# Reordered engine programs, contiguous weight pieces and a shorter last variance in a fused transformer block

### Which function is being tuned?

```python
x = x + attn(layernorm(x), w_qkv, w_out)
x = x + ffn(layernorm(x), ...)

def attn(x, w_qkv, w_out):
    q, k, v = split(einsum('bse,ehd->bshd', x, w_qkv), 3, axis=-1)
    logits = einsum('bqhd,bkhd->bhqk', q, k) / sqrt(64)
    probs = softmax(where(tril, logits, neg), axis=-1)
    out = einsum('bhqk,bkhd->bqhd', probs, v)
    return einsum('bshd,hde->bse', out, w_out)

def ffn(x, ln1_g, ln1_b, w1, b1, ln2_g, ln2_b, w2, b2):
    h = layer_norm(x, ln1_g, ln1_b)
    h = einsum('bsd,hd->bsh', h, ternary_quant(w1)) + b1
    h = layer_norm(gelu(h), ln2_g, ln2_b)
    return einsum('bsh,dh->bsd', h, ternary_quant(w2)) + b2
```

### Which lines change?

It moves calls within the lists of ScalarE, VectorE, GpSimd and TensorE. The host lays each piece of w_qkv out as one contiguous block, and the DMA reads it so. The copy of a step's transposes for two key tiles becomes one copy of 512 columns. The last layer norm's variance takes two operations in a row rather than three, for which a second extra column of gT holds -1. Two of the warming matmuls move from before the transposes of x to behind them. The core of the diff:

```diff
 CORES = 8
+W_PIECES = ((0, 1), (1, 2), (2, 4), (4, 8))
...
         V_STEPS = [(0, 0), (1, 0), (0, 1), (1, 1)]
-        WARM = (6, 4, 2)
+        WARM = (6, 2, 4)
...
             for n, (a, z) in enumerate(W_PIECES):
-                sp.dma_start(w_sb[:, a:z], w_qkv[:, a:z]).then_inc(w_loaded[n], 16)
+                piece = w_qkv[a * P * 3 * PD:z * P * 3 * PD].rearrange("(p r) -> p r", p=P)
+                sp.dma_start(w_sb[:, a:z].rearrange("p n c d -> p (n c d)"), piece).then_inc(w_loaded[n], 16)
...
             nc.gpsimd.memset(ones[:], 1.0)
-            nc.gpsimd.memset(gT[:], 1.0).then_inc(zeroed, 1)
+            nc.gpsimd.memset(gT[:, :, :, P:P + 1], 1.0)
+            nc.gpsimd.memset(gT[:, :, :, P + 1:], -1.0).then_inc(zeroed, 1)
...
             k_low(2)
-            join_qk(0)
             k_low(3)
             normalise(0)
             normalise(1)
             v_low(1)
+            join_qk(0)
             join_qk(1)
             join_qk(2)
             join_qk(3)
             normalise(2)
+            normalise(3)
             join_qk(4)
-            normalise(3)
+            normalise(4)
+            normalise(5)
             join_qk(5)
             join_qk(6)
...
                     return
-                for kt in range(keys(s) // P):
-                    cols = slice(2 * kt * P, 2 * (kt + 1) * P)
-                    nc.scalar.copy(probsT[:, s, cols], ps_T[s][:, cols]).then_inc(probsT_ready, 1)
+                cols = slice(0, 2 * keys(s))
+                nc.scalar.copy(probsT[:, s, cols], ps_T[s][:, cols]).then_inc(probsT_ready, keys(s) // P)
...
-            for n in range(2):
-                for c in range(2):
-                    w_high(n, c)
-            qk_high(0)
+            w_high(0, 0)
+            w_high(0, 1)
+            w_high(1, 0)
+            w_high(1, 1)
             w_high(2, 0)
             w_high(2, 1)
+            qk_high(0)
             qk_high(1)
             v_high(0)
+            exponential(0, 0)
             qk_high(2)
             w_high(3, 0)
             w_high(3, 1)
             qk_high(3)
-            exponential(0, 0)
             exponential(0, 1)
+            v_copy(0)
             exponential(1, 0)
             exponential(1, 1)
+            weight_sum(0)
             v_high(1)
-            weight_sum(0)
-            v_copy(0)
             probsT_copy(0)
             qk_high(4)
+            qk_high(5)
+            weight_sum(1)
+            exponential(2, 0)
             probsT_copy(1)
-            qk_high(5)
-            exponential(2, 0)
             exponential(2, 1)
+            qk_high(6)
             exponential(3, 0)
             exponential(3, 1)
-            weight_sum(1)
...
                                         ALU.subtract, ALU.mult).then_inc(x_normed, 1)
-            q_low(0)
-            for j in range(QT):
+            def xT_high(j):
+
                 dve.wait_ge(xT_made, j + 1)
                 nc.vector.tensor_copy(xT_hi[:, j * P:(j + 1) * P], ps_xT[j]).then_inc(xT_half, 1)
-            for j in range(QT):
+
+            def xT_low(j):
+
                 dve.wait_ge(xT_half, j + 1)
                 nc.vector.tensor_tensor(xT_lo[:, j * P:(j + 1) * P], ps_xT[j], xT_hi[:, j * P:(j + 1) * P].bitcast(F32),
                                         ALU.subtract).then_inc(xT_ready, 1)
-            q_low(1)
...
                 dve.wait_ge(gram_made, HC * (f + 1))
-                sums = ps_gram[f][:, P:P + 1]
-                nc.vector.tensor_scalar(sum_sq[:, f:f + 1], sums, sums, -LN_EPS * HID * HID, ALU.mult, ALU.add)
-                nc.vector.tensor_tensor_reduce(out=diagonal[:, f], in0=ps_gram[f][:, 0:P], in1=ident[:], scale=1.0,
-                                               scalar=0.0, op0=ALU.mult, op1=ALU.add,
-                                               accum_out=sq_sum[:, f:f + 1]).then_inc(sq_ready, 1)
+                nc.vector.tensor_scalar(sum_sq[:, f:f + 1], ps_gram[f][:, P:P + 1], ps_gram[f][:, P + 1:P + 2],
+                                        LN_EPS * HID * HID, ALU.mult, ALU.add).then_inc(sq_ready, 1)
                 dve.wait_ge(sq_ready, f + 1)
-                nc.vector.scalar_tensor_tensor(out=var3[:, f:f + 1], in0=sq_sum[:, f:f + 1], scalar=float(HID),
-                                               in1=sum_sq[:, f:f + 1], op0=ALU.mult,
-                                               op1=ALU.subtract).then_inc(var3_ready, 1)
-                nc.vector.tensor_scalar(neg_mean[:, f:f + 1], sums, -1.0 / HID, None, ALU.mult).then_inc(mean_ready, 1)
+                nc.vector.tensor_tensor_reduce(out=diagonal[:, f], in0=ps_gram[f][:, 0:P], in1=ident[:], scale=float(HID),
+                                               scalar=sum_sq[:, f:f + 1], op0=ALU.mult, op1=ALU.add,
+                                               accum_out=var3[:, f:f + 1]).then_inc(var3_ready, 1)
+                nc.vector.tensor_scalar(neg_mean[:, f:f + 1], ps_gram[f][:, P + 1:P + 2], 1.0 / HID, None,
+                                        ALU.mult).then_inc(mean_ready, 1)
...
+            xT_high(0)
+            q_low(0)
+            xT_high(1)
+            xT_low(0)
+            xT_low(1)
+            q_low(1)
+            q_low(2)
             qk_low(0)
-            q_low(2)
-            dve.wait_ge(consts, 2)
             qk_low(1)
             mask_and_max(0)
             v_low(0)
+            mask_and_max(1)
+            q_low(3)
             qk_low(2)
-            q_low(3)
-            mask_and_max(1)
+            qk_low(3)
             invert(0)
-            qk_low(3)
             invert(1)
             v_copy(1)
             mask_and_max(2)
-            mask_and_max(3)
             qk_low(4)
             qk_low(5)
-            out_copies(0)
+            mask_and_max(3)
+            v_copy(2)
             invert(2)
-            v_copy(2)
             mask_and_max(4)
             invert(3)
+            qk_low(6)
             mask_and_max(5)
-            qk_low(6)
+            out_copies(0)
             qk_low(7)
             invert(4)
+            invert(5)
             v_copy(3)
             mask_and_max(6)
-            invert(5)
             mask_and_max(7)
             mask_and_max(8)
             mask_and_max(9)
...
             ln3(0)
             subtract_mean(0)
+            ln3(1)
             output(0)
-            ln3(1)
...
             project_qk(2)
+            scores(1)
             project_qk(3)
-            scores(1)
             project_v(0)
             project_v(1)
-            project_qk(4)
             scores(2)
             scores(3)
+            project_qk(4)
             transpose_probs(0)
             project_qk(5)
+            weigh_values(0)
             transpose_probs(1)
-            weigh_values(0)
-            weigh_values(1)
             project_v(2)
+            project_qk(6)
             scores(4)
             scores(5)
-            project_qk(6)
+            weigh_values(1)
             project_qk(7)
+            project_v(3)
             transpose_probs(2)
-            project_v(3)
...
             gram(0, (0, 1, 2))
-            gram(0, (3,))
             transpose_h(1)
             down(0, range(HC))
             up(1, range(HC))
+            gram(0, (3,))
...
+    pairs = w_qkv.reshape(E, H // 2, 2, 3, D).transpose(0, 1, 3, 2, 4).reshape(E, H // 2, 3, 2 * D)
     shared = {
-        "w_qkv": w_qkv.reshape(E, H // 2, 2, 3, D).transpose(0, 1, 3, 2, 4).reshape(E, H // 2, 3, 2 * D),
+        "w_qkv": np.concatenate([pairs[:, a:z].reshape(-1) for a, z in W_PIECES]),
```

More of the change, by code:

```diff
@@ L33, in build_block @@
     S, E = x.shape
-    _, PAIRS, _, PD = w_qkv.shape
+    PAIRS, PD = w_out.shape[1], w_out.shape[0]
     D = PD // 2
@@ L57, in build_block @@
     out_tiles = out.rearrange("(q p) e -> p q e", p=P)
-    W_PIECES = ((0, 1), (1, 2), (2, 4), (4, 8))
     with ExitStack() as ctx:
@@ L119, in build_block @@
         sum_sq = sb("sum_sq", [P, QT])
-        sq_sum = sb("sq_sum", [P, QT])
         diagonal = sb("diagonal", [P, QT, P])
@@ L329, in _ @@
             normalise(2)
+            normalise(3)
             join_qk(4)
-            normalise(3)
+            normalise(4)
+            normalise(5)
             join_qk(5)
             join_qk(6)
-            join_qk(7)
-            normalise(4)
-            normalise(5)
             normalise(6)
             normalise(7)
+            join_qk(7)
             normalise(8)
@@ L423, in _ @@
             qk_high(3)
-            exponential(0, 0)
             exponential(0, 1)
+            v_copy(0)
             exponential(1, 0)
             exponential(1, 1)
+            weight_sum(0)
             v_high(1)
-            weight_sum(0)
-            v_copy(0)
             probsT_copy(0)
             qk_high(4)
+            qk_high(5)
+            weight_sum(1)
+            exponential(2, 0)
             probsT_copy(1)
-            qk_high(5)
-            exponential(2, 0)
             exponential(2, 1)
+            qk_high(6)
             exponential(3, 0)
```

(40 more changed lines are left out.)

### What does the profiler show before the change?

The page is one execution under the profiler, slowest core; times in us unless marked ns, Lnnn a source line. Parts: engine busy times, 40 slices in busy tenths (PEclk is TensorE's granted clock), DMA queues, the critical chain, the costliest instruction groups (busy, mean ns, idle before and its releaser), DMA issues.

```text
span 53.2 us, 1267 instructions; the slowest of 8 cores (51.8 to 53.2 us)
## 1 busy us (share of the span) xinstructions
PE 47.3 (89%) x414; PEld 41.1 (77%) x414; DVE 35.7 (67%) x159; ACT 34.9 (66%) x118; POOL 29.4 (55%) x45
## 2 busy tenths in 40 slices
PE   0999996999669999999999999999999999999800
PEld 0999995877358766897988987888778799999600
DVE  0063468793958769959997799984699704885540
ACT  4502329546999999999999989997910964017000
POOL 4925331900679997999994979359540704004210
PEclk9999999999999999999999999999999999999999
DMA  0495799994100000000000000000000000000101
GB/s 0 117 190 121 191 340 324 313 298 158 72 3 0 0 18 0 6 0 0 0 0 0 12 0 0 0 0 0 0 0 0 0 12 0 0 0 0 49 0 49
DMA packets 1573, 3.02 MB, mean 57 GB/s; under 512 B 160, under 2 KB 1056, under 8 KB 1568
## 3 DMA queue, kind: packets, MB, share of 16 engines
q1 hardware_dynamic: 1568, 2.96, 19.3%
HBM read 2.83 MB, written 0.13 MB: 56 GB/s over the span
## 4 chain that ended last, share of the span: by engine, by line
PE 66%; DMA 18%; SPq 3%; POOL 2%; ACT 2%; DVE 1%; issue 1%; DVEq 0%
DMA w_sb<-w_qkv 18%; PE bank L837 13%; PE bank L822 12%; PE bank L806 9%; PE bank L858 8%; PE bank L888 4%; PE bank L894 4%; PE bank L903 3%; PE bank L871 3%; SPq L246 2%; PE bank L776 2%; POOL w_lo L277 2%; ACT w_hi L358 2%; PE bank L778 2%; PE bank L777 2%; PE bank L786 1%
## 5 line engine op out<-in xcount | busy, mean ns | idle before, releaser
L292 POOL TENSOR_TENSOR probs<-probs,inv_total 128x512 f32<-128x512 f32 (+1 forms) x15 | 13.5, 913 | 3.3 <-DVE inv_total L540 3.2
L386 ACT ACTIVATE probs<-probs,neg_max 128x256 f32<-128x256 f32 (+1 forms) x32 | 14.4, 460 | 0.0
L533 DVE CUSTOM_DVE_ANT_0 probs<-bank,mask 128x256 f32<-128x256 f32 (+1 forms) x32 | 9.7, 351 | 0.9 <-PE bank L806 0.8
L822 PE MATMUL bank<-ident,probs 128*128 128x128 f32 x48 | 7.6, 280 | 0.0
L837 PE MATMUL bank<-probsT,v_sb 128*64 128x128 f32 x96 | 7.3, 282 | 0.1
L398 ACT COPY probsT<-bank 128x256 f32<-128x256 f32 x18 | 5.7, 384 | 2.6 <-PE bank L822 2.6
L909 PE MATMUL bank<-ident 128*128 128x128 f32 x24 | 5.3, 406 | 1.4 <-POOL ident L260 1.4
L277 POOL TENSOR_TENSOR w_lo<-w_sb,w_hi 128x128 fp32r<-128x128 f32 (+2 forms) x4 | 2.9, 732 | 6.6 <-ACT w_hi L358 6.6
L386 ACT ACTIVATION_READ_ACCUMULATOR probs<-probs,neg_max 128x1 f32 x32 | 6.5, 202 | 0.0
L837 PEld LDWEIGHTS bank<-probsT,v_sb 128*64 128x64 f32 x96 | 5.2, 136 | 1.5 <-issue 0.9
L358 ACT ACTIVATE w_hi<-w_sb 128x128 fp32r<-128x128 f32 (+2 forms) x8 | 2.9, 412 | 5.1 <-DMA w_sb<-w_qkv 5.1
(11 more groups left out here) (103 smaller groups left out, 100.2 us busy)
## 6 DMA issues: line engine op xcount, KB each, us to landing
w_sb<-w_qkv SPq DMA_DIRECT2D x1, 768.0 KB, 9.8
wo_sb<-w_out SPq DMA_DIRECT2D x1, 512.0 KB, 10.6
wf_sb<-w_ffn SPq DMA_DIRECT2D x1, 512.0 KB, 11.4
w_sb<-w_qkv SPq DMA_DIRECT2D x2, 192.0 KB, 4.1
w_sb<-w_qkv SPq DMA_DIRECT2D x1, 384.0 KB, 5.8
x_sb<-x SPq DMA_DIRECT2D x1, 128.0 KB, 2.2
out<-y SPq DMA_DIRECT2D x2, 64.0 KB, 1.6
col_sb<-columns SPq DMA_DIRECT2D x1, 71.0 KB, 10.9
```

Of the source, the lines that this page charges most:

```text
L292: nc.gpsimd.tensor_tensor(p_, p_, inv_total[:, s].unsqueeze(2).to_broadcast([P, 2, keys(s)]), ALU.mult).then_inc(probs_ready, 1)
L386: nc.scalar.activation(p_, p_, ACT.Exp, bias=neg_max[:, s, h:h + 1], scale=-1.0, accum_out=total[:, s, h:h + 1]).then_inc(exp_done, 1)
L533: nc.vector.tensor_tensor_reduce(out=probs[:, s, h, 0:k], in0=ps_score[s][h], in1=mask[:, 2 * P - k:], scale=1.0, scalar=MASKED, op0=ALU.a ...
L822: last = nc.tensor.transpose(ps_T[s][:, o:o + P], probs[:, s, h, kt * P:(kt + 1) * P], ident[:])
```

### How long did it take before?

| | before |
|---|---|
| median of 3 runs | 55.1 us (55.03 to 55.41) |
| profiled execution, its own time | 55.13 us |
| its span on the slowest core | 53.2 us (cores 51.8 to 53.2) |
| TensorE matmul busy | 47.3 us, 89% of the span |
| VectorE, ScalarE, GpSimd busy | 35.7, 34.9, 29.4 us |
| granted TensorE clock, mean of the cores | 0.994 to 1.000 |
| w_qkv pieces, issue to landing | 4.1, 4.1 (median of two), 5.8, 9.8 us |

### What was expected?

TensorE was taken to bound the kernel, almost without a break from 15.05 to 50.29 us. Terms 0.45 + 0.1 + 0.15 - 0.1 = 0.6 us took 55.1 to 54.5 us, 8 times in 10 between 53.4 and 55.5 us.

### Faster or slower?

The changed kernel takes 56.96 us (median of 4 runs, 56.5 to 57.11), the kernel before 55.12 us beside it: a ratio of 1.033, 95% interval 1.025 to 1.040.

The account below looks back on a forecast made before the run.

Parts of the forecast that it names:

- the strongest way to the other side: TensorE at scores(2) and scores(3) waits for VectorE's low parts behind q_low(3), about 1 us: 55.9 us; slower by over 1%: 0.14.
- the sum: Whole kernel: 0.45 + 0.1 + 0.15 - 0.1 = 0.6 us won, from 55.1 to 54.5 us.
- gain of 0.45 us from filled idle time: TensorE between 13 and 15 us: two score calls ahead of project_qk(4) win half of 0.88 us idle time.
- forecast gain of 0.6 us: Whole kernel: the net of all terms, from 55.1 to 54.5 us.
- single copy of a step's transposes: ScalarE: one copy for two frees it, but TensorE is as full there; counted as 0.1 us won.
- forecast for the end: Moving gram(0, (3,)) fills the stall in which gram(1) waits for gelu, 0.15 us won; the variance wins nothing.
- shorter variance: Last layer norm: worth nothing, as the last output also waits for centred, which waits for down(1).
- warming calls: TensorE, after the transposes: four instead of two calls cost about 0.1 us.
- layout: Transfer of w_qkv's pieces: little expected, as the last piece shares the queues with w_out and w_ffn.

### Why was the prediction wrong?

The prediction was 54.5 us, faster by 0.6 us; the kernel became slower by 3.3%, at 56.96 us, outside its range of 53.4 to 55.5 us.

The main cause: three calls were moved to where they hold up the first matmuls behind the projections. On ScalarE the split of the third weight piece (w_high(2, ...)) now precedes the rounding of the first projection (qk_high(0)); on VectorE q_low(2), of the same piece, precedes qk_low(0); on TensorE scores(1), which waits for the first mask, precedes project_qk(3). TensorE's wait for its first scores grew from at most 0.4 us to between 0.7 and 2.7 us over the eight cores, and on many cores (13 of 32 core executions) the granted clock then fell from 1.00 to 0.50 for a while, which left a mean of about 0.97. With those three calls put back, and all else left as changed, the kernel took 1.002 of the time before (0.998 to 1.006). The first two calls were only put back together; with them alone put back, 3 of 32 core executions still fell and three of four runs took 55.66 to 56.19 us.

The loss has two parts, and the trace of the profiled execution tells them apart. The first scores began at 9.78 to 11.08 us on the eight cores, where they had begun at 8.94 to 9.19 us: that is mostly the wait. From there to the first transposes of the probabilities the three cores that kept their clock took 6.36 us each, and the five that fell 7.73 to 7.79 us: 1.4 us, the price of the lower clock. From those transposes to the start of the last output all eight took 34.0 us. Between the slowest core before (span 53.2 us) and after (55.2 us) the first scores came 2.05 us later (11.08 against 9.03), the stretch to the transposes took 0.31 us more (7.79 against 7.48, as that core had idled there before) and the rest 0.32 us less (34.03 against 34.35), 2.04 us in all. Over all four runs the mean span was 53.05 us on cores that kept their clock, 54.67 us on those that fell, and about 52.2 us in the kernel before; the 1.6 us between the first two hold some waiting too, as the cores that fell had waited 1.6 to 2.7 us in the profiled execution and the others 0.7 to 1.7 us. The time is that of the slowest of eight cores, and in each of the four runs two to five cores fell. With the idle time filled by eight unused matmuls no core execution of 32 fell, and the ratio, from two runs of four, was 1.017 and not 1.033, while the first scores came no sooner.

The Trainium skill, in "TensorE: Matmul & The Clock Gate", section "HAM oscillation — how this bites in real kernels", describes a kernel whose TensorE waits for a transfer between bursts of matmuls and starts the next burst at the lower clock. The trace here agrees in part: a core that had waited 2.6 us for a weight piece fell to 0.50, but later, as it resumed at 1.00 at 11.08 us and was at 0.50 from 13 to 16 us.

Step by step:

- The loss that was named as the strongest way to the other side had the right kind, an in-order engine's new wait for a weight piece, but the wrong place: scores(2) and scores(3) behind the fourth piece, priced at about 1 us. In the changed kernel neither waited for it on any core. Once the three calls were put back scores(2) did wait there, 0.5 us on seven cores and 0.9 us on one; this is that line on core 6:

```profile
PE bank L812 <- DVE qk_lo L525: 0.5, 1, 0.5
```

- The step that failed: the sum held nothing for new waits ahead of 13 us, since the new order was followed only around 13 to 15 us, where the trace of before showed idle time, and not call by call from the first scores on, where qk_high(0) and q_low(2) stood in the same diff. The wait there measured 0.7 to 2.7 us.
- The clock was in no term of the sum. The profile before showed 1.00 in every stretch, and it was taken for given. There TensorE had been busy from 6.9 us on with no wait over 0.5 us, and the change lengthened the first of its waits there.
- The gain of 0.45 us from filled idle time was read from one core. On the profiled core the last piece took 9.8 us to land, and TensorE idled 0.88 us between 13 and 15 us; on the seven others it landed after 8.2 to 8.9 us, and TensorE was busy for 1.81 or 1.82 us of these 2. The same stretch of the kernel before, on core 0:

```profile
13.00:15.00 2.00, 1.82 (x12) 1.36 (x12) 1.56 (x8) 2.00 (x9) 2.00 (x2) 1.00 0.04 14
```

  The order had little to fill there. Nor did the forecast gain of 0.6 us show once the three calls were put back: 1.002 (0.998 to 1.006) leaves 0.1 us of it at most. From the first scores to the first transposes of the probabilities TensorE then took 6.87 to 8.07 us, where it had taken 6.48 to 7.48 us.
- The single copy of a step's transposes was counted as 0.1 us, and no gain is shown to be its own: from the first transposes of the probabilities to the start of the last output it is 34.1 to 34.4 us on the cores before and 34.0 us after, with 0.12 us from the end (the next point) and all other moves of that stretch in it.
- The forecast for the end was near. Moving the last part of the first variance product (gram(0, (3,))) was counted as 0.15 us; from the start of gram(0) to the start of the last output it is 5.48 or 5.49 us on every core before and 5.36 or 5.37 us after, so 0.12 us was won. The shorter variance was counted as nothing, and from its first operation to the inverse root on GpSimd it took 0.70 us on the slowest core before and 0.69 us on the slowest after. The reason given for that, that the last output waits for the subtracted mean, held of the kernel before only; after, the inverse root comes last.
- The warming calls were counted as a cost of 0.1 us. The first projection began at 6.58 to 7.04 us on the cores before and at 6.62 to 7.43 us after; with the calls as before the changed kernel took 1.032, so nothing of the loss is shown to be theirs.
- The layout was rightly counted as little: with the old layout the changed kernel still took 1.035.

### What carries over to other kernels?

In a program with in-order engines, follow a new order call by call from the first instruction, and ask of every call that now stands ahead of another which transfer it needs: a call that waits for a late piece holds up everything behind it that has its data. Read the idle time that a reorder is to fill from all cores, since one core's late transfer may be all there is. Price an early wait of TensorE at its length and at what the clock does after it; a few unused matmuls in the gap show which part is which.

### What did the runs show beyond that?

A wait of TensorE does not bring the fall on every time. In the profiled runs, cores fell after waits of 1.5 to 2.7 us for the first scores, and others kept 1.00 after 1.5 to 2.1 us; where several short waits came close together (0.4, 0.6 and 0.5 us) a core fell too, while one with waits of 0.4, 0.9 and 0.5 us, further apart, kept 1.00. So one profile of one core could have shown either: with the first two of the three moves made alone to the kernel before, no core of the profiled run fell, and 6 of the 40 core executions of all its runs did.

With contiguous pieces the third piece's latest landing among eight cores was 6.8 to 7.1 us after issue in each of five profiled runs; with the old layout it was 6.2 to 6.5 us in each of five others. It was not tried why.
